# The values product of four heads in one attention step instead of four

## The diff under test

In every step k with k >= 5 and k % 4 == 1 all four key tiles of quad (k - 5) // 4 are multiplied, one after the other; the other steps have no piece. The order of the pieces is kept, as are the matmuls, the semaphores and the order on the other engines. The last piece of quad 14, which stood behind the last step, now lies in step 61; quad 15 stays behind the last step.

```diff
-def piece_at(k):
-
-    n = (k - 5) // 4
-    return (n, (k - 5) % 4) if k >= 5 and n < G // 4 else None
+def quad_at(k):
+
+    return (k - 5) // 4 if k >= 5 and k % 4 == 1 else None
...
-        UNIT_PE = {-2: ["X"], 0: ["P", "N3"], 1: ["A3"], 2: ["J0", "C3"], 3: ["J1"], 4: ["J2"], 5: ["G3"], 7: ["J3"],
+        UNIT_PE = {0: ["P", "N3"], 1: ["A3"], 2: ["J0", "C3"], 3: ["J1"], 4: ["J2"], 5: ["G3"], 7: ["J3"],
...
                 if k + 1 < G:
                     spare_bank_free(k)
                     row_scores(k + 1)
-                if piece_at(k):
-                    values(*piece_at(k))
+                if quad_at(k) is not None:
+                    for m in range(JT):
+                        values(quad_at(k), m)
                 if k + 2 < G:
                     fold(k + 2)
                 for name, b in MID_AT.get(k, []):
...
             def mid(name):
-                if name == "X":
-                    return values(G // 4 - 2, 3)
                 if name == "P":
                     return last_values()
```

More of the change, by code:

```diff
@@ L284, in post_ln_layer @@
         LAST_POOL, END_POOL = {2: ["F2"], 10: ["F3"], 25: ["W0"], 29: ["W1"]}, ["W2", "W3"]
-        mid_order = [x for k in sorted(UNIT_PE) for x in UNIT_PE[k] if x not in ("X", "P")]
+        mid_order = [x for k in sorted(UNIT_PE) for x in UNIT_PE[k] if x != "P"]
         mid_sem = {"N": (s_sa, 2), "A": (s_saT, 1), "C": (s_xpre, 1), "G": (s_zlo, 1), "J": (s_lgs, 1), "M": (s_gTs, 1)}
```

## What the kernel has to compute

```python
y = jnp.einsum('bnd,hde->bhne', x, Wkqv) + bkqv[None, :, None, :]
k, q, v = y[..., :Dm], y[..., Dm:2 * Dm], y[..., 2 * Dm:]
A = jnp.einsum('bhnd,bhmd->bhnm', q, k) / jnp.sqrt(jnp.float32(Dm))
A = jnp.where(mask[None, None], A, -jnp.inf)        # causal
A = jax.nn.softmax(A, axis=-1)
sa = jnp.einsum('bhnm,bhmd->bnhd', A, v).reshape(Bm, Nm, Dm)
return sa @ Wp + bp
...
x = _layernorm(x + attention(x))
x = _layernorm(x + experts(x))
```

## Baseline

| | |
|---|---|
| median of 3 runs | 549.78 us (549.52 to 556.27) |
| the profiled execution | 549.99 us, span 548.1 us |
| PE busy | 519.8 us (95%) |
| DVE, ACT, POOL busy | 362.6, 321.6, 292.3 us |
| values product (L1053), 512 matmuls | 47.1 us busy, mean 444 ns |
| exp (L630), 64 | 85.0 us busy, mean 1329 ns |
| PE in the chain that ended last | 85% |
| PE from 33 to 54 us | 20.31 of 21.00 us busy, granted clock 1.00 |
| PE from 54 to 130 us | 76.00 of 76.00 us busy, granted clock 1.00 |
| PE from 335 to 548 us (experts) | 195.10 of 213.00 us busy, granted clock 0.97 |

### One profiled run, no edit

One profiled execution on the slowest core, in us unless ns is written; L12 is line 12 of the kernel. 1 busy time (PEld: TensorE's weight loads), 2 busy tenths in 40 slices (PEclk: granted clock), 3 DMA queues, 4 the chain that ended last, 5 costly groups with the idle time before them and its releaser, 6 DMA issues.

```text
span 548.1 us, 9075 instructions
## 1 busy us (share of the span) xinstructions
PE 519.8 (95%) x2996; PEld 415.4 (76%) x2996; DVE 362.6 (66%) x968; ACT 321.6 (59%) x444; POOL 292.3 (53%) x530
## 2 busy tenths in 40 slices
PE   4999999999999999999999998799999999999992
PEld 4977877787887778778778876676787888887781
DVE  7775555555755555755556752676988878778876
ACT  2234444444344444444453447259999999999983
POOL 1456555554655554655555651666893343527734
PEclk9799999999999999999999999989999999999996
DMA  8600000000000000000000010004503403302002
GB/s 294 190 0 2 1 1 1 2 1 2 1 1 1 1 1 1 0 2 2 1 0 2 2 57 2 1 8 114 172 20 115 136 0 134 119 15 78 0 1 77
DMA packets 16234, 21.37 MB, mean 39 GB/s; under 512 B 1056, under 2 KB 11680, under 8 KB 15424
## 3 DMA queue, kind: packets, MB, share of 16 engines
q1 hardware_dynamic: 15904, 19.79, 11.1%
q10 hardware_dynamic: 288, 1.05, 0.5%
HBM read 19.72 MB, written 1.11 MB: 38 GB/s over the span
## 4 chain that ended last, share of the span: by engine, by line
PE 85%; DVE 5%; ACT 3%; POOL 2%; issue 2%; DMA 1%; POOLq 0%; DVEq 0%; SPq 0%; ACTq 0%
PE ps_sT L999 13%; PE ps_sT L998 13%; PE ps_sT L997 13%; PE ps_o L1053 8%; PE ps_sT L1038 7%; PE ps_rows L1015 6%; PE ps_t L997 6%; PE ps_t L998 4%; PE ps_t L999 4%; PE ps_rows L997 2%; PE ps_rows L998 2%; PE ps_rows L999 2%; ACT p L630 1%; DMA wkT<-in_wkT 1%; DVE h_lo L956 1%
## 5 line engine op out<-in xcount | busy, mean ns | idle before, releaser
L742 DVE CUSTOM_DVE_ANT_0 row_scratch<-ps_rows,causal_row 128x256 bf16<-128x256 f32 (+3 forms) x256 | 110.3, 487 | 88.7 <-PE ps_rows L1015 88.6
L630 ACT ACTIVATE p<-ps_sT,p_bias 128x1280 f32<-128x1280 f32 x64 | 85.0, 1329 | 120.6 <-PE ps_sT L1038 120.6
L956 DVE TENSOR_TENSOR h_lo<-h,h_hi 128x512 fp32r<-128x512 f32 x128 | 101.1, 797 | 35.4 <-ACT h_hi L707 34.2
L472 POOL TENSOR_SCALAR_AFFINE_SELECT p<-p 128x256 f32<-128x256 f32 x128 | 49.0, 406 | 114.8 <-ACT p L630 114.8
L707 ACT ACTIVATE h_hi<-h 128x512 fp32r<-128x512 f32 x128 | 81.0, 632 | 4.1
L997 PE MATMUL ps_sT<-t_hi,xt_hi 128*128 128x512 f32 (+3 forms) x256 | 80.7, 315 | 1.8 <-ACT p L630 1.6
L999 PE MATMUL ps_sT<-t_hi,xt_lo 128*128 128x512 f32 (+3 forms) x256 | 82.3, 321 | 0.0
L998 PE MATMUL ps_sT<-t_lo,xt_hi 128*128 128x512 f32 (+3 forms) x256 | 82.2, 321 | 0.0
L595 POOL TENSOR_TENSOR acc<-acc,y_g 128x512 f32<-128x512 f32 x27 | 45.1, 1670 | 63.9 <-DVE y_g L980 63.8
L624 ACT ACTIVATE t_hi<-ps_t,t_bias 128x512 fp32r<-128x512 f32 x64 | 44.2, 691 | 58.2 <-PE ps_t L999 58.1
L1038 PE MATMUL ps_sT<-diag,onesr 128*128 128x512 f32 (+1 forms) x192 | 71.5, 372 | 0.0
(11 more groups left out here) (187 smaller groups left out, 962.2 us busy)
## 6 DMA issues: line engine op xcount, KB each, us to landing
gate_b<-gates_by_expert SPq DMA_DIRECT2D x6, 1024.0 KB, 4.7
w_raw<-in_w1T SPq DMA_DIRECT2D x8, 256.0 KB, 5.0
w_raw<-in_w2T SPq DMA_DIRECT2D x8, 256.0 KB, 5.5
w_rows<-in_w SPq DMA_DIRECT2D x8, 256.0 KB, 5.7
gate_b<-gates_by_expert SPq DMA_DIRECT2D x8, 256.0 KB, 4.0
wkT<-in_wkT SPq DMA_DIRECT2D x2, 516.0 KB, 7.2
wqT<-in_wqT ACTq DMA_DIRECT2D x2, 512.0 KB, 5.8
x_T<-in_xT SPq DMA_DIRECT2D x4, 256.0 KB, 7.9
```

Of the source, the lines that this page charges most:

```text
L472: ins = pool.affine_select(out=view, in_=view, compare_op=ALU.is_ge, fill=0.0, base=0, pattern=[[0, 2], [1, P]], channel_multiplier=-1)
L630: act.activation(p32[:, g % NP, :], sT, ACT.Exp, bias=p_bias[:], scale=float(D) ** -0.5).then_inc(s_exp, 1)
L742: ins = dve.tensor_tensor_reduce(row_scratch[:, bk, at:at + n], ps_rows[:, bk, at:at + n], causal_row[:, N - n:N], 1.0, 2 * MASKED, ALU.ad ...
L956: dve.tensor_tensor(h_lo[:, v.r % NH, :], h32[:, v.r % NH, :], h_hi[:, v.r % NH, :].bitcast(f32), ALU.subtract).then_inc(s_hlo, 1)
```

## Forecast, written ahead of the run

The prediction took TensorE as the bound in the attention steps; 14 us of stops behind exp, less 9 us for switches, plus 1 us in the last steps gave +6 us, so 555.8 us, range 550.5 to 560.5 us.

## On the chip

The edit cost 0.78% of the run time.

The changed kernel took 555.76 us, median of 20 runs (551.96 to 559.78), the kernel before in the same comparison 550.08 us (549.11 to 556.61): a ratio of 1.0078, 95% interval 1.0050 to 1.0107. Run again beside the kernel before, the same changed kernel took 552.44 us against 552.52 us, ratio 1.0031 (0.9978 to 1.0083). The two profiled executions differ by 2.3 us, 550.4 against 548.1 us. Why the medians say so different things is taken up in the first experiment and in the one with an added matmul; in short, the times of both kernels fall into three groups about 3 us apart, and group for group the changed kernel is 2 to 3 us slower.

The account below looks back on a forecast made before the run.

Parts of the forecast that it names:

- The steps without a piece: Attention steps left without a product piece: 4.24 us each because of exp, where 3.84 us would do without a stop.
- the stop: Scores in a step without a piece wait for ScalarE's exp: a loss of 0.40 us each.
- How many: Of 44 empty steps from step 5 on, 9 cover the wait; 35 x 0.40 = 14 us are added.
- The switches: 45 switches to a piece saved in attention: 0.13 to 0.28 us each, taken as 0.20 us, 9 us gained.
- The last steps: The last attention steps, which have no fold, add about 1 us.
- The way to the other side: In attention, a stop costs only 0.17 us (6 us), a switch gives 0.28 us (12.6 us): 543 us.

Follow-up runs that it names:

- the first experiment: The changed kernel run once more without an edit, beside the kernel before: 552.44 us against 552.52 us, ratio 1.0031 (0.9978 to 1.0083).

## Review

### Why the prediction came out as it did

The main cause of the measured outcome: attention got 2.8 us longer, because stops behind exp cost slightly more than the regrouping of the product gives back. 33 steps in which TensorE does only row scores, fold and scores last 4.24 us instead of the 3.84 us that their work needs, 13.2 us in all, as the next scores must wait for ScalarE's exp of 1.33 us. Up to the start of step 61, 42 switches into and out of a piece of the product are gone and give back 11.3 us, and the last three steps add 1.05 us. With exp cut to half of its columns from head 8 on the stops behind it vanished (such a step took 3.83 us) and the changed kernel took 538.9 us, and 283.36 - 273.27 = 10.1 us less in attention than the kernel before with the same short exp.

- The steps without a piece: they were forecast at 4.24 us, from the first four steps of the kernel before, and were 4.24 us. Taking the stop as 0.40 us by the spacing of the steps, not as the 0.17 us of idle time that a row prints, was right: one more matmul of 0.23 us in each of 33 of these steps added 0.06 us in all.
- How many: 35 were forecast, the 44 steps without a piece less the 9 that have a transpose or a projection ahead of the scores. 33 of them are 4.24 us long. The other two, steps 62 and 63, have no fold and are not such steps: they wait for exp longer, 0.93 and 1.51 us of idle time, and belong to the last steps. The profile counts 39 waits for exp after against 5 before: the 33, these two where one stood before (0.94 us), and four ahead of step 5 in both.
- The switches: this is the term that was mis-sized. It was taken as 0.20 us each, 9 us in all, from a range of 0.13 to 0.28 us. Measured is 0.27 us, 12.2 us for all 45: 0.13 us for the change from row scores to product and on to the fold, as forecast, and (2.71 - 2.29) / 3 = 0.14 us because the four pieces hold TensorE for 2.71 us apart and 2.29 us together. The records of single matmuls put 0.11 us of this at a piece's end: from the start of the last matmul of the piece of 512 columns it was 0.52 us to the fold behind it, and 0.41 us to the next piece. The trace of before had the number: the last quad was already done in one there, 32 matmuls in 2.36 us, whereas the four pieces' rows sum to 1.07 + 0.85 + 0.64 + 0.42 = 2.98 us. Each row ends about 0.07 us behind the start of the next work, so the difference is (2.98 - 2.36 - 3 x 0.07) / 3 = 0.14 us a piece.
- The last steps: from the start of step 61 to the last quad's product 17.65 us after and 16.60 us before, 1.05 us more. This is all they add. The forecast had about 1 us for them and, beside it, two stops (0.8 us) and three switches (0.6 us) that lie in these steps too; the two nearly cancel.
- The sum by rows is therefore 33 x 0.40 - 42 x 0.27 + 1.05 = +2.9 us (measured +2.8 us), not the +6 us forecast; the 0.07 us too little for a switch makes 3.2 us of the difference. That the median moved by 5.7 us, to 555.76 us where 555.8 us was forecast, is luck and not the merit of the sum: it is 2.8 us of attention, and for the rest that in that comparison 15 of 20 executions of the changed kernel lay in the groups 3 and 7 us up, against 5 of 20 of the kernel before. In the second comparison it was 4 of 10 against 11 of 19, and the medians were equal. In two profiled executions above the lowest group the extra time lay in the set-up, which ran longer at 1.2 GHz: the first product came 3.50 and 6.55 us later than in the lowest. Whether the change has any part in the groups' shares is not settled; the times of both kernels show them.
- The way to the other side, a stop of 0.17 us and a switch of 0.28 us, was right in its second half and wrong in its first. With the stop at 0.40 us no gain is left; with the short exp, which takes most stops away, the gain is there.

### What to carry to other kernels

Where an engine is fully busy, a piece of work between two uses of a single buffer can be what covers another engine's turn on it (here 4.33 us of work with the smallest piece, against a step of 4.24 us that exp allows): before bunching such pieces, work out the shortest step that the loop of scores, exp and scores allows, and keep each step's work just above it. Measure a piece and a stop by the spacing of starts, and price both sides, since here +13 and -11 us, and +1 us in the last steps, left +3 us. Two single executions that differ by 3 us should be cut at common instructions and compared stretch by stretch before the change is given the credit or the blame.

### What the runs showed of the hardware

- Products of 32 columns in the four column groups overlap: the matmuls of four heads, one in each group, start within 0.02 us of one another and are up to 0.617 us long. 32 of them back to back held TensorE for 2.29 us, the same in four separate pieces of eight 2.71 us. The Trainium skill, page "TensorE: Matmul & The Clock Gate", section "Part 3: Packing small matmuls — row/col tiling", says that matmuls with outputs in different column groups run concurrently. The trace agrees: eight matmuls of 0.59 to 0.617 us, 4.8 us if they stood in line, hold TensorE for 1.00 us.
- The set-up runs at 1.2 GHz for 6.8 us in one execution, 13.7 us in another and 20.5 us in a third, with the same set-up program: in the changed kernel, and in the same with 33 more matmuls that cost nothing in attention, the granted clock from 16 to 30 us was 0.76 and 0.51, and the spans were 550.4 and 554.0 us. In the second case the rows show TensorE busy for 14.00 of 14.00 us, and the clock is low all the same. What it did before: in the second case the fall (16.3 us) comes during 32 matmuls of one column, in the first (19.1 us) 1.7 us behind the same ones, with matmuls of 8 to 144 columns in between. What decides how long it lasts stays open.
- A second fall to 1.2 GHz, near the start of the expert part, is in every profile: from 357.4 to 361 us before, from 357 to 364 us after. In both kernels it comes within 5.37 us in which TensorE waits for VectorE. The longer one is no cost that can be seen, as the stretch from the last product on was 213.3 us before and 213.0 us after.
